# Edge phases of a graph and expert kernel: another place for one sum on TensorE and one addition on VectorE, and loop bodies of twelve steps

**Trace summary.** One profiled execution on the slowest core, in us unless ns is written; L12 is line 12 of the kernel. 1 busy time (PEld: TensorE's weight loads), 2 busy tenths in 40 slices (PEclk: granted clock), 3 DMA queues, 4 the chain that ended last, 5 costly groups with the idle time before them and its releaser, 6 DMA issues. The chain is left out here.

```text
span 2519.2 us, 42149 instructions
## 1 busy us (share of the span) xinstructions
PE 1698.9 (67%) x9654; PEld 1218.5 (48%) x9655; DVE 1721.4 (68%) x6178; ACT 1106.3 (44%) x3557; POOL 1647.6 (65%) x1505
## 2 busy tenths in 40 slices
PE   2568777778867214048986518888888888885288
PEld 1246555656645113026554406656666666653255
DVE  7887787777866776962224428878878788778442
ACT  2344454544542111212120007777878788763132
POOL 0366676776766888887777866656666667540467
PEclk7777887888877657569786758999999999997695
DMA  4233333333499600000010133333333335873262
GB/s 115 78 98 98 96 100 98 98 100 90 99 79 80 120 2 2 2 2 3 2 3 3 16 92 92 98 82 92 94 90 88 89 94 90 82 75 72 90 134 45
DMA packets 161629, 181.62 MB, mean 72 GB/s; under 512 B 91513, under 2 KB 128795, under 8 KB 161414
## 3 DMA queue, kind: packets, MB, share of 16 engines
q0 software_dynamic: 71680, 141.24, 29.9%
q1 hardware_dynamic: 76290, 24.12, 4.3%
q10 hardware_dynamic: 13444, 13.96, 2.2%
HBM read 153.32 MB, written 28.92 MB: 72 GB/s over the span
## 5 line engine op out<-in xcount | busy, mean ns | idle before, releaser
L586 POOL DMA_INDIRECT work<-table_gnn,small x496 | 489.9, 988 | 311.8 <-issue 260.2
L569 POOL DMA_INDIRECT edges_by_src<-stage_pay,stage_pos x400 | 538.4, 1346 | 122.8 <-issue 117.0
L1713 DVE TENSOR_REDUCE work<-bank 125x4 f32<-125x512 f32 x496 | 305.6, 679 | 72.4 <-PE bank L825 72.1
L750 PE MATMUL bank<-work 128*125 128x257 f32 x992 | 285.8, 444 | 37.8 <-DVE work L1644 37.8
L740 PE MATMUL bank<-acc_all,work 125*128 x992 | 210.5, 311 | 145.4 <-DVE small L1556 145.0
L610 POOL DMA_INDIRECT rows<-table_gnn,work x176 | 174.8, 993 | 127.0 <-PE bank L720 61.0
L750 PEld LDWEIGHTS bank<-work 128*125 128x125 f32 x992 | 211.6, 222 | 81.1 <-DVE work L1644 44.1
L1084 ACT ACTIVATE work<-bank 125x1024 bf16<-125x1024 bf16 (+4 forms) x179 | 103.0, 586 | 312.6 <-PE bank L870 151.1
L821 PE MATMUL bank<-work,ident_n 125*125 125x512 bf16 x496 | 207.5, 418 | 36.8 <-DVE work L1713 36.8
L1556 DVE CUSTOM_DVE_ANT_0 bank<-work,bank 128x256 f32<-128x256 f32 x496 | 200.8, 448 | 46.0 <-DMA work<-table_gnn,small 36.7
L610 POOL DMA_INDIRECT tmp_all<-table_gnn,work x160 | 161.6, 1010 | 84.8 <-issue 50.6
(11 more groups left out here) (494 smaller groups left out, 3884.3 us busy)
## 6 DMA issues: line engine op xcount, KB each, us to landing
work<-table_gnn,small POOLq DMA_INDIRECT x496
x_by_expert<-work ACTq DMA_DIRECT2D x1, 7196.0 KB, 35.2
tmp_all<-x_by_expert SPq DMA_DIRECT2D x14, 514.0 KB, 4.8
edges_by_src<-stage_pay,stage_pos POOLq DMA_INDIRECT x400, 2.6
table_gnn<-rows ACTq DMA_DIRECT2D x1, 3295.9 KB
table_gnn<-rows ACTq DMA_DIRECT2D x1, 3137.2 KB
x_rows<-in_x_dram SPq DMA_DIRECT2D x1, 3125.0 KB
out_dram<-x_rows SPq DMA_DIRECT2D x1, 3125.0 KB
```

What stands on the lines that cost most here:

```text
L569: pool.indirect_dma_start(out=buckets[which], out_offset=bass.IndirectOffsetOnAxis(ap=stage_pos[par][:, c:c + 1], axis=0), in_=stage_pay[p ...
L586: pool.indirect_dma_start(out=far0[slot % 2][:, j, 0:S0], out_offset=None, in_=table0, in_offset=bass.IndirectOffsetOnAxis(ap=ebuf0[slot % ...
L750: mm = pe.matmul(bank[6 + k % 2][0:BN, 0:S0], hot_w[:, j, :], far0[slot % 2][:, j, 0:S0], start=(jj == 0), stop=(jj == SUB - 1))
L1713: dve.tensor_reduce(tile_max[slot % 2][:, j, :], bank[(slot * T + j) % 3][0:BN, :].rearrange("p (h e) -> p h e", h=H), AX.X, ALU.max).then ...
```

**Old kernel.**

- time, median of 3 runs (lowest to highest): 2523.57 us (2523.51 to 2526.68)
- the profiled execution's own time; its span: 2520.98 us; 2519.2 us
- TensorE matmul busy: 1698.9 us (67%)
- VectorE busy: 1721.4 us (68%)
- ScalarE busy: 1106.3 us (44%)
- GpSimd busy: 1647.6 us (65%)
- in 1700 to 1800 us (second edge phase): TensorE, VectorE, ScalarE, GpSimd busy: 88.74, 84.29, 76.89, 64.67 us of 100
- granted TensorE clock there: 0.96

**Computes.**

```python
x_h = jnp.einsum('nf,hfc->nhc', x, weight)
alpha = alpha_src[row] + alpha_dst[col]
alpha = jax.nn.leaky_relu(alpha, negative_slope=0.2)
alpha_max = jax.ops.segment_max(alpha, row, num_segments=num_nodes)
alpha = jnp.exp(alpha - alpha_max[row])
alpha_sum = jax.ops.segment_sum(alpha, row, num_segments=num_nodes)
alpha = alpha / jnp.clip(alpha_sum[row], 1e-16)
messages = alpha[:, :, None] * x_h[col]
out = jax.ops.segment_sum(messages, row, num_segments=num_nodes)
```

**Patch.** On TensorE the third sum of the step before moves from behind the own scores to ahead of them, and the fourth moves ahead of the second set of key rows. On VectorE the four additions keep their order, and each is made one place earlier: the first ahead of the own maxima, the second behind them, the third while ScalarE forms the exponentials, the fourth behind the first four maxima. In both phases the loop body holds twelve steps instead of six, so the loop makes two turns instead of four; the counts per turn follow.

```diff
-TURNS = (NH - 4) // 6
+UNROLL = 12
+TURNS = (NH - 4) // UNROLL
 def edge_steps(engine, body, *counts):
...
-        for u in range(1, 7):
-            body(it * 6 + u, u % 6, lambda k, by=3, u=u: it * (6 // by) + (u + k) // by, 4)
+        for u in range(1, UNROLL + 1):
+            body(it * UNROLL + u, u % 6, lambda k, by=3, u=u: it * (UNROLL // by) + (u + k) // by, 4)
     for c, per in counts:
         c.leave(TURNS, per)
-    for n in range(1 + 6 * TURNS, NH):
+    for n in range(1 + UNROLL * TURNS, NH):
...
# TensorE, edges1
                 if had:
                     sums1(n - 1, before, 1)
+                    sums1(n - 1, before, 2)
                 keep_busy(n)
                 own_scores(n, slot)
...
                 if had:
-                    sums1(n - 1, before, 2)
+                    sums1(n - 1, before, 3)
                 if left >= 2:
                     key_rows(later, 1, u + 3, 1 - par)
-                if had:
-                    sums1(n - 1, before, 3)
...
# VectorE, edges1
+                add_before(0)
                 own_tops(n, slot)
-                add_before(0)
-                weigh(n, slot, lap, left, lambda: add_before(1))
+                add_before(1)
+                weigh(n, slot, lap, left, lambda: add_before(2))
                 for q in range(IPH):
                     if left >= 1:
                         tops(n + 1, slot + 1, range(q * SUB, (q + 1) * SUB))
-                    if q < 2:
-                        add_before(2 + q)
+                    if q == 0:
+                        add_before(3)
```

More of the change, by code:

```diff
@@ L1259, in _ @@
             near_norms(0, 0, range(5, T))
-            edge_steps(act, edges0, (asked, 6))
+            edge_steps(act, edges0, (asked, UNROLL))
             act.wait_ge(S["zeros_ready"], 1)
@@ L1288, in _ @@
             own_nodes1(0, 0, first=True)
-            edge_steps(act, edges1, (asked, 12))
+            edge_steps(act, edges1, (asked, 2 * UNROLL))
             for b in range(NB):
@@ L1771, in _ @@
             do(dve.memset(rest, 0.0))
-            edge_steps(dve, edges0, (own, 6 * STEPS0), (asked, 6))
+            edge_steps(dve, edges0, (own, UNROLL * STEPS0), (asked, UNROLL))
             for k, b in zip((2, 3), item_regs(0, NH - 1, (2, 3))):
@@ L2080, in _ @@
             own_rows(0, 0, first=True)
-            edge_steps(dve, edges1, (own, 6 * STEPS1), (asked, 12))
+            edge_steps(dve, edges1, (own, UNROLL * STEPS1), (asked, 2 * UNROLL))
             for k, b in enumerate(item_regs(1, NH - 1)):
```

**Predicted.** The prediction took a second-phase step as one loop around VectorE, 23.9 us long, with VectorE waiting for TensorE's scores. Gains of 34, 10 and 7 us sum to 51 us, giving 2473 us, range 2455 to 2500.

**Effect.** Run time stayed within half a per cent, down by 0.41%.

| | before | after |
|---|---|---|
| time, median (lowest to highest) of 12 runs each | 2522.01 us (2511.76 to 2529.01) | 2509.11 us (2501.83 to 2522.61) |
| ratio after to before, 95% interval | | 0.9959 (0.9940 to 0.9977) |
| the profiled execution's own time; its span | 2520.98; 2519.2 us | 2519.95; 2518.1 us |
| VectorE's per-step operation of the first phase, first to last start | 142.35 to 827.53 us: 685.2 | 141.57 to 818.56 us: 677.0 |
| second phase, own rows of the first to those of the last step | 1522.64 to 2278.16 us: 755.5 | 1517.75 to 2276.43 us: 758.7 |

The change makes the kernel 12.9 us faster; 51 us were forecast. The profiled execution lies near the slow end of the runs after, so its own span hardly differs from that of before.

What follows compares the result with a forecast made beforehand.

Steps and rivals of the forecast that it cites:

- 34 us for the reorder: Second edge phase: moving one TensorE sum into idle time removes nearly all of VectorE's 1.59 us wait; 26 steps at 1.3 us.
- 10 us for two turns of the loop in the second phase: Second edge phase: twelve steps a turn remove two of three back edges, about 5 us each.
- 7 us for two in the first: First edge phase: two of three back edges go, taken at 3.5 us each with TensorE refilling as well.
- the 1.3 us for a step: Second edge phase: gain per step from the 1.59 us wait, with 0.3 us kept for the moved addition's wait.
- The named risks: What may hold back: TensorE nearly filling the shorter step, gathers hiding the first phase's 7 us; worst, the moved addition waiting.
- The strongest contrary case: Addition ahead of the own maxima waits about 2 us in each of 30 steps, TensorE runs late: about 2535 us.
- The third, that the end of the first phase hides its gain: End of the first edge phase: if bound by gathers, it would hide that phase's 7 us.

**Why the prediction was wrong.**

The forecast was 2473 us, 51 us below the kernel before: 34 us for the reorder (26 steps of the second phase at 1.3 us each), 10 us for two turns of the loop in the second phase and 7 us for two in the first. Measured were 2509.11 us, 12.9 us below the kernel before. Its direction was right and its size was not.

**The main cause: most of the 34 us of the reorder was never there to gain, and what was there TensorE's clock took.** More filler (matmuls whose result nothing uses; twelve a step in the new order and fourteen in the old, where both had eight) in TensorE's idle time held its granted clock in the second phase at 0.97 for both orders of the step. The new order then took 2486.15 us beside 2494.87 us for the old, each with twelve steps a turn: the reorder is worth 8.7 us, so about 25 of the 38 us that are missing lie in that one term. (Two separate comparisons with the kernel before, 0.9899 and 0.9894, had shown no difference at all.) Without the added filler the reorder is worth nothing that can be measured: the whole change took 0.9959 of the time before, and the longer loop bodies alone 0.9955. So two steps of the forecast failed, the 1.3 us for a step and the silent assumption that every step keeps the clock of the steady ones; the smaller rest is in the turns. The parts come from separate comparisons and add up only roughly.

**The clock: it fell, and the sum had no term for it.** In the traces the granted clock of the second phase fell from 0.95 to 0.90, and TensorE needed 669 instead of 641 us for the same matmuls. Steps at full clock (2.4 GHz) took 23.1 to 23.6 us after the change. Steps at 0.93, in which the clock fell to 1.2 GHz for a while behind the own scores (the matmuls that bring the maxima back to the edges), took 24.2 to 24.8 us, and the worst of the loop without a turn 28.2 to 29.3 us. What lowers it is TensorE's idle time around the own scores. With twelve filler matmuls ahead of them instead of eight, the changed kernel took 0.9899 and, in a second comparison, 0.9855 of the time before, instead of 0.9959, at a clock of 0.97; with none it took 1.0098, at 0.86. With twelve, a step at full clock is no shorter than with eight (23.49 and 23.48 us): the gain is in the steps whose clock was held. That TensorE is busier after the change is not the cause, as of these three kernels the one with the most work on it was the fastest.

The Trainium skill (TensorE: Matmul & The Clock Gate, Part 1: The HAM clock gate) says of the gate: "the default state is throttled, and activity releases the throttle." The two filler runs agree, with clocks of 0.97 and 0.86.

Why a gap lowers the clock in one step and not in the next stays open: in the changed kernel gaps of 0.99 and 0.53 us, ahead of and behind the own scores, were followed by the low clock, and gaps of 1.12 and 0.73 us were not, and the old order had 1.50 and 0.46 us in steps at full clock. The same section of the Trainium skill says that the gate judges activity in windows that run freely beside the program, which would let equal gaps fall differently; no run here shows that.

**The gain of a step at full clock was mis-sized: about 0.5 us, not 1.3.** The forecast read that VectorE stood still 1.59 us in each step ahead of the first maxima, that a sum moved into TensorE's idle time would take that wait away, and kept back 0.3 us for the moved addition. The wait and its cure were right: at full clock the wait is gone. But the average step at full clock went from 23.87 us (16 steps before) to 23.40 us (7 steps after). In a step of 23.48 us the trace has five small new waits of 0.24 to 0.33 us, 1.43 us together: for the moved sum, for scores that TensorE writes later in the step, and in issue around operations that had started without a wait. The forecast had set aside 0.3 us for the first of them only. At 0.5 us a step, 26 steps would give some 12 us; with the clock held 8.7 us were measured.

Part of that gain is lost outside the usual steps. The addition that now stands ahead of the own maxima waits for its sum at every turn, where TensorE itself stalls: 2.86 us at the one turn that is left, 4.6 to 5.9 us at the three turns of the kernel with the reorder and six steps a turn. That one, the reorder alone, took 1.0065 of the time before. The written-out steps at the end do not follow the shorter step either: the last five took 133.33 us before, 135.84 us after and 133.57 us with twelve fillers. In two of them VectorE waits for the edges of a later step, still on their way by DMA: 2.4 and 1.9 us before, 6.5 and 7.3 us after, 7.7 and 8.0 us with twelve fillers.

**The turns: the mechanism was right, about two thirds of the sum arrived.** With twelve steps a turn as the only change the kernel took 0.9955 of the time before, a gain of 10.8 us instead of 17. That is the whole of what the change gives as it stands. The first phase became 8.2 us shorter in the trace of the changed kernel, against 7 forecast, but the second began only 4.9 us earlier. In the second phase a turn cost 6.8 us before (29.04 and 25.55 us for two steps of 23.9), so two were worth more than the 10 us forecast. But in the old order too, steps far from the turn lost their clock with the longer bodies, twice three in a row at 25.40 to 27.27 us, 14.6 us in all above steps of 23.9. With the clock held by fourteen fillers, the old order with twelve steps a turn took 0.9898.

**The named risks.** The forecast said that TensorE's work would nearly fill the shorter step; what mattered was the opposite, the idle time that is left in it. The strongest contrary case, a moved addition that waits 2 us in every step, did not come: it waits 0.26 us in a usual step. It came at the turns alone. The third, that the end of the first phase hides its gain, came in part: of some 8 us the second phase kept 4.9, as GpSimd's row of transfers between the phases was 7.5 us ahead of the kernel before at 831 us and only 5.4 us at 933 us.

**What to carry to other kernels.**

Before a wait is counted as a gain, list what the bound engine meets next: of 1.59 us that were taken away, 1.43 us came back as five small waits, and a sum over steps at full clock is only as good as that clock. When work is moved between idle gaps of TensorE, look at the granted clock of each step before and after, step by step, and measure once with more and once with less filler: here the pair told the clock from the work. An addition moved ahead of a loop's turn can cost more there than in a usual step: here it waited 0.26 us in a usual step and 2.86 to 5.9 us at a turn, where TensorE and VectorE both stood still.

**What the runs showed of the hardware that had not been expected.**

Idle gaps of 0.99 and 0.53 us in a step of 24.27 us were followed by a fall of its clock from 2.4 to 1.2 GHz, while gaps of the same size in other steps were not; filling most of the gap ahead of the own scores (0.26 us left) raised the clock of the phase from 0.90 to 0.97. The price: a step without a turn took 29.33 us at 0.71, with TensorE busy 27.51 us, against 23.48 us at 1.00, with TensorE busy 20.62 us. A turn of the loop with a body of six steps showed as 2.4 to 3.4 us of issue on VectorE, and in the kernel before two consecutive steps then took 6.8 us more.
